# GpSimd's large prologue work is put back, the last tiles are sorted into two groups of lists, and three batches of the final sum run beside the last tiles

**Trace summary.** The page is one execution under the profiler, slowest core; times in us unless marked ns, Lnnn a source line. Parts: engine busy times, 40 slices in busy tenths (PEclk is TensorE's granted clock), DMA queues, the critical chain, the costliest instruction groups (busy, mean ns, idle before and its releaser), DMA issues.

```text
span 338.9 us, 7215 instructions
## 1 busy us (share of the span) xinstructions
PE 256.9 (76%) x2286; PEld 146.6 (43%) x2287; DVE 224.6 (66%) x567; ACT 157.5 (46%) x273; POOL 176.1 (52%) x306
## 2 busy tenths in 40 slices
PE   5945868886999898979978287977599999996000
PEld 3613423332434343423433065755377767775000
DVE  5599899995889888978936048574345545553380
ACT  2332466664796678657687042411123323232032
POOL 8991755553363767465762603565533333435091
PEclk9989899997999999979999879997889999999655
DMA  6356024331022322232100300122311211110633
GB/s 178 96 120 165 21 58 108 94 93 38 3 68 67 84 80 84 75 89 62 41 19 24 94 11 16 49 65 94 113 55 49 61 42 50 44 34 25 187 91 93
DMA packets 32785, 24.07 MB, mean 71 GB/s; under 512 B 5604, under 2 KB 31687, under 8 KB 32728
## 3 DMA queue, kind: packets, MB, share of 16 engines
q1 hardware_dynamic: 28784, 18.55, 20.5%
q0 software_dynamic: 2624, 4.47, 4.2%
q10 hardware_dynamic: 1344, 0.62, 0.8%
HBM read 10.56 MB, written 6.80 MB: 51 GB/s over the span
## 4 chain that ended last, share of the span: by engine, by line
PE 48%; DVE 30%; issue 6%; another core or an unknown queue 5%; ACT 3%; DMA 3%; POOL 2%; SPq 0%; ACTq 0%; POOLq 0%; DVEq 0%
PE slot L1528 13%; DVE negm L955 11%; PE pvo L1544 7%; PE pvo L1295 6%; PE slot L1277 4%; PE slot L1536 3%; PE slot L1257 3%; DVE early L938 3%; PE slot L1250 2%; DVE stats L971 2%; PE misc L1303 2%; ACT Pt L824 2%; DMA Qs<-chosen_scratch 1%; PE misc L1521 1%
## 5 line engine op out<-in xcount | busy, mean ns | idle before, releaser
L955 DVE TENSOR_REDUCE negm<-slot 128x2 f32<-128x1024 f32 (+2 forms) x96 | 96.2, 1041 | 17.6 <-PE slot L1257 14.0
L824 ACT ACTIVATE Pt<-slot 128x1024 f32<-128x1024 f32 (+1 forms) x96 | 81.4, 880 | 38.7 <-PE slot L1277 32.7
L692 POOL DMA_INDIRECT chosen_scratch<-Pt x39 | 38.2, 979 | 62.9 <-ACT Pt L872 59.8
L577 POOL TENSOR_SCALAR_AFFINE_SELECT Pt<-Pt 128x512 f32<-128x512 f32 x56 | 35.9, 649 | 41.7 <-ACT Pt L824 41.6
L1528 PE MATMUL slot<-GUW,Pt 128*128 x156 | 56.4, 486 | 0.0
L1295 PE MATMUL pvo<-Pt,V 128*9 128x128 f32 (+3 forms) x512 | 48.0, 447 | 3.7 <-issue 2.7
L1126 DVE COPY Pt<-slot 128x256 f32<-128x256 f32 x39 | 16.5, 423 | 40.3 <-PE slot L1536 35.4
L872 ACT ACTIVATE Pt<-pvo,Pt 128x128 f32<-128x128 f32 x39 | 14.3, 367 | 59.7 <-PE pvo L1544 43.2
L1277 PE MATMUL slot<-Qs,Ks 64*128 64x512 bf16 (+3 forms) x256 | 32.5, 307 | 11.6 <-DVE negm L955 11.3
L603 POOL DMA_INDIRECT rows_scratch<-rows,place x32 | 31.7, 989 | 16.6 <-DVE place L1029 9.0
L1544 PE MATMUL pvo<-DW,Pt 128*128 (+1 forms) x234 | 33.9, 282 | 4.8 <-ACT Pt L872 3.9
(11 more groups left out here) (222 smaller groups left out, 384.9 us busy)
## 6 DMA issues: line engine op xcount, KB each, us to landing
Pt<-rows_scratch SPq DMA_DIRECT2D x39, 65.0 KB
Qs<-chosen_scratch SPq DMA_DIRECT2D x8, 256.0 KB, 4.9
Qs<-early SPq DMA_DIRECT2D x12, 128.0 KB, 2.7
Qs<-DW SPq DMA_DIRECT2D x12, 128.0 KB, 2.4
Ks<-DW SPq DMA_DIRECT2D x12, 128.0 KB, 2.4
GUW<-in_L_ffn_gate_proj_dram SPq DMA_DIRECT2D x8, 176.0 KB
GUW<-in_L_ffn_up_proj_dram SPq DMA_DIRECT2D x8, 176.0 KB
Ks<-early SPq DMA_DIRECT2D x9, 128.0 KB, 2.8
```

The source lines that it names most:

```text
L577: pool.affine_select(out=v, in_=v, compare_op=ALU.is_ge, fill=0.0, base=0, pattern=[[0, HQ], [1, P]], channel_multiplier=-1).then_inc(sele ...
L692: pool.indirect_dma_start(chosen_scratch, bass.IndirectOffsetOnAxis(xg[:, ring, C:C + 1].bitcast(U32), 0), ys[:, ring % OUT_RING, :], None ...
L824: act.activation(p_view(g % 2, kb)[:, h0:h0 + heads, :].rearrange("p (c a) q -> p a c q", a=2), t_view(u, k_slot(g, u)), ACT.Exp, scale=SC ...
L955: dve.tensor_reduce(negm[:, g % 2, :, h0 // 2:(h0 + heads) // 2, qb], s_view(u, q_slot(g, u)), AX_X, ALU.max, negate=True).then_inc(max_do ...
```

**Starting point.**

- median of 3 runs: 339.32 us (338.37 to 340.75)
- profiled execution: 340.66 us, span in the trace 338.9 us
- granted TensorE clock, mean: 0.925
- busy over the span: PE 256.9 us (76%), DVE 224.6 (66%), POOL 176.1 (52%), ACT 157.5 (46%)
- chain that ended last: PE 48%, DVE 30%, issue 6%, another core or an unknown queue 5%, ACT 3%, DMA 3%

**Reference program.**

```python
x = layernorm(x + attention(x))      # 16 heads of 8 features, causal, LoRA added to both projections
x = layernorm(x + experts(x))        # router: softmax, top 2 of 8; an expert is 128 -> 352 -> 128, silu(gate) * up
```

**Modification.**

- **Prologue.** POOL clears no stack before DVE has split batches 0 and 1 (`low_out[1]` at 2). The stack of batch 1 is cleared by ACT (two activations with a zero column spread over 2048 columns), between its copies of `xT`. The value and input biases move to later steps, and `residual` waits for its own batch's bias alone; DVE's wait for all four is gone.
- **Tables.** `tables(1)` stands ahead of the first tile, with `old_tiles()` behind it. The last phase has 16 lists in place of 8: first what is left of the eight experts' rows of batches 0 to 2, then the rows of batch 3. So tiles 0 to 30 (`OLD_TILES` = 31) hold every row of batches 0 to 2.
- **End.** SP loads the results of batches 0 to 2 when tile 30's scatter has landed, those of batch 3 at the end in halves, the second by ACT's queue. All additions are on DVE; it does batches 0 to 2 as soon as its last tile is done. The last half batch is stored from ACT's queue.

The core of the diff (the last steps of the prologue and of the loop, and the tables without their unchanged arithmetic):

```diff
+    OLD_TILES = (2 * (B - 1) * T + E * (P - 1)) // P
+    LISTS = 2 * E
-    POOL_ADDS = (1, 2, 3)
...
+            for j in range(OLD_TILES - RING, OLD_TILES):
+                sp.wait_ge(y_scattered[j % RING], 16 * (j // RING + 1))
+            for b in range(B - 1):
+                for j in range(2):
+                    sp.dma_start(back[:, b, j], chosen[j, :, b * TB:(b + 1) * TB, :]).then_inc(back_loaded[b], 16)
             for r in range(RING):
                 sp.wait_ge(y_scattered[r], 16 * len(range(r, ET, RING)))
-            for b in range(B):
-                for j in range(2):
-                    sp.dma_start(back[:, b, j], chosen[j, :, b * TB:(b + 1) * TB, :]).then_inc(back_loaded[b], 16)
+            sp.sem_inc(rows_done, 1)
+            for j in range(2):
+                sp.dma_start(back[:, B - 1, j, 0:TB // 2], chosen[j, :, (B - 1) * TB:B * TB - TB // 2, :]).then_inc(back_loaded[B - 1], 16)
...
-            for b in range(1, B - 1):
-                clear_stacks(pool, b)
-                load_ones(b)
+            load_ones(1)
...
                 split_max(g + 2)
                 if g < 4:
-                    add_bias(2)
+                    value_bias(3)
+                else:
+                    add_bias(g // 4)
...
                 if g < 4:
-                    add_bias(3)
+                    add_bias(0)
 
             pool.wait_ge(late_loaded, 16 * LATE_DMAS)
+
+            pool.wait_ge(low_out[1], 2)
             value_bias(0)
-            add_bias(0)
-            add_bias(1)
+            clear_stacks(pool, 2)
+            load_ones(2)
             split_max(0)
-            value_bias(1)
             clear_stacks(pool, B - 1)
             load_ones(B - 1)
             split_max(1)
...
+            add_bias(B - 1)
             for n in (6, 7):
                 scatter_rows(B - 3, n)
...
-            for b in POOL_ADDS:
-                pool.wait_ge(back_loaded[b], 32)
-                xb = X[:, b * TB:(b + 1) * TB, :].rearrange("p t c -> p (t c)")
-                pool.tensor_tensor(xb, xb, back[:, b, 0].rearrange("p t c -> p (t c)"), ALU.add).then_inc(first_added, 1)
-                last_deviation(b - 1)
-            for b in range(max(POOL_ADDS), B):
+            for b in range(B):
                 last_deviation(b)
...
+            def clear_second():
+                act.wait_ge(ident0, 2)
+                for stack in (Qs, Ks):
+                    flat = stack[:, QPB:2 * QPB].rearrange("p g c t -> p (g c t)").bitcast(F32)
+                    last = act.activation(flat, pick[:, 0:1].broadcast_to([P, QPB * T]), ACT.Copy)
+                last.then_inc(cleared[1], 1)
+
             copy_xT(0)
+            clear_second()
             copy_xT(1)
...
             def residual(b):
 
+                dve.wait_ge(xb_ready, b + 1)
                 dve.wait_ge(proj_full, b + 1)
...
-            dve.wait_ge(xb_ready, B)
             dve.wait_ge(lists_ready, 1)
             for g in range(4, G - 2):
                 step(g)
             step(G - 2)
             tables(0)
             step(G - 1)
+            tables(1)
+            old_tiles()
...
-                    if s == 1:
-                        tables(1)
...
+            for b in range(B - 1):
+                add_old(b)
                 if b:
                     shift(b - 1)
+            shift(B - 2)
+            add_last()
             shift(B - 1)
```

More of the change, by code:

```diff
@@ L902, in _ @@
                 last.then_inc(norm2, 1)
+            act.wait_ge(rows_done, 1)
+            for j in range(2):
+                act.dma_start(back[:, B - 1, j, TB // 2:TB], chosen[j, :, B * TB - TB // 2:B * TB, :]).then_inc(late_back, 16)
+            for b in range(B):
+                normed2(b)
+            half = slice(B * TB - TB // 2, B * TB)
+            act.wait_ge(last_half, 1)
+            act.dma_start(out_tiles[:, half, :], X[:, half, :]).then_inc(out_stored, 16)
         @block.vector
@@ L1030, in place_rows, with whole_tiles @@
                                          op0=ALU.mult, op1=ALU.add).then_inc(place_ready, 1)
-            def tables(p):
-                first, n = TILES_FROM[p], TILES_FROM[p + 1] - TILES_FROM[p]
-                ends_all = p == PHASES - 1
-                past_p, pastn_p = past[:, 0:n, :], pastn[:, 0:n, :]
-                expert_p, first_p, behind_p = expert_f[:, 0:n], first_f[:, 0:n], behind[:, 0:n]
-                dve.wait_ge(counted, p + 1)
-                link(dve.scalar_tensor_tensor(out=over[:, :, :], in0=steps16[:, :, :], scalar=0.0 if ends_all else float(P - 1),
+            def whole_tiles(out, p, rounding):
+                link(dve.scalar_tensor_tensor(out=over[:, :, :], in0=steps16[:, :, :], scalar=float(rounding),
@@ L1160, in expert_step, with add_results, add_old, add_last @@
                         tables(2)
-            copy_xT(0, 0)
-            expert_steps(dve, expert_step)
+            def add_results(b, t0, t1):
+                for j in range(2):
+                    tiles = X[:, b * TB + t0:b * TB + t1, :]
+                    link(dve.tensor_tensor(tiles, tiles, back[:, b, j, t0:t1], ALU.add))
+            def add_old(b):
+                dve.wait_ge(back_loaded[b], 32)
+                add_results(b, 0, TB)
+                statistics(X[:, b * TB:(b + 1) * TB, :], mv2[:, b])
+            def add_last():
+                b = B - 1
+                for semaphore, t0, t1 in ((back_loaded[b], 0, TB // 2), (late_back, TB // 2, TB)):
+                    dve.wait_ge(semaphore, 32)
+                    add_results(b, t0, t1)
+                statistics(X[:, b * TB:(b + 1) * TB, :], mv2[:, b])
             def shift(b):
```

111 lines of the change are left out of this document (64 added, 47 removed).

**After the run.** The edit saved 5.1% of the run time.

The changed kernel takes 321.41 us (median of 4 runs, 320.87 to 322.04); the kernel before, on the same chip, 338.85 (4 runs). The ratio is 0.949, 95% interval 0.943 to 0.955. The profiled execution took 321.58 us with a span of 319.8, granted clock 0.928. Forecast: 321.6. The spans of the two traces differ by 19.1 us and the medians by 17.4, as the profiled execution before (340.66) lay 1.8 above its median.

The account below looks back on a forecast made before the run. No engine bounds the whole, so each part was priced in its own stage. Gains of 6.8 + 3.2 + 0.1 + 7.6 = 17.7 us from the profiled 340.66 gave 323.0, or 321.6 as median; range 317.5 to 327.5.

Parts of the forecast that it names:

- Adding the bounds: The prediction's statement that, with the terms' bounds added, the forecast case alone covers 318.5 to 325 us.
- Prologue, 6.8: Up to the first row maximum: with POOL silent DVE's casts cost 0.43 us each, gaining 6.8 us, bounds 5.5 and 8.0.
- the path that was named: In the prologue: SP's last key part issued at 18.4 to 19.9, first scores 2.3 us later, at 20.7 to 22.2.
- Biases that move into steps 6 and 10: Input biases, 1.8 us each, lie where POOL waits for exponentials, so they cost nothing as long as those pauses stand.
- The wait for four biases, 3.2: At step 4: removing DVE's wait for all four output biases gains 3.2 us, bounds 0.2 and 3.6.
- Rival 1: At step 4: the removed wait comes back as another, 3.0 of the 3.2 us stay, total 324.6; chance 12%.
- Tables, 1.6 and 1.5: In the tile loop: moving `tables(1)` ahead of the first tile gains 1.6 us; longer `tables(2)` costs 1.5 us.
- Rival 3: Ahead of the first tile: the standstill holds DVE itself, 4.6 us of table work falls behind it, total 326.2; chance 10%.
- End, 7.6: After the tiles: early loads and additions of batches 0 to 2 gain 7.6 us, bounds 6 and 8.5.
- Rival 4: Last eight tiles: slower, as traffic of the new loads stops the engines' signals, +34.6 us, total 356; chance 3%.
- Rival 2: In the prologue: casts slow only partly because of POOL, 5.1 of 8.8 us stay, total 326.7; chance 7%.
- 5 and 6: Rivals: no change, gains given back, 338 to 341 us, 3%; better, PE's clock stays at 2.4 GHz, 316 to 318, 6%.

Follow-up runs that it names:

- bias_later: The changed kernel with the input biases of batches 1 and 2 added one step later, behind the selections of steps 7 and 11: 316.35 us, ratio 0.936.
- old_prologue: The changed kernel with POOL's order of the kernel before in prologue and biases, and no clear on ACT: 323.32 us, ratio 0.962.
- wait_only: The kernel before with one edit, each residual waiting for its own batch's bias instead of DVE waiting for all four: 334.01 us, ratio 0.985.
- tables_in_loop: The changed kernel with `tables(1)` and `old_tiles()` put back into step 1 of the tile loop: 321.88 us, ratio 0.950.
- old_end: The changed kernel with SP's, POOL's, ACT's and DVE's code of the end as in the kernel before: 325.99 us, ratio 0.965.
- paced_later: The changed kernel with biases one step later and POOL's eight scatters of batch 2's rows in pairs, each waiting for a tile's transposition: 312.18 us, ratio 0.931.

**Why the prediction was right, point by point.**

The time was right to 0.2 us, the mechanisms mostly, the sizes of five stretches not; that their errors cancel is luck. Against the forecast, 0.8 us were lost in the prologue and 2.1 in step 7, and 1.2 were won in step 4, 0.8 in step 11 and 2.8 at tiles 11 to 15. The range was not what "Adding the bounds" says: the terms' bounds as they stand add up to 317.6 to 327.5, not to 318.5 to 325.

- **Prologue, 6.8: measured 6.0** at the first maximum, and 5.2 to 7.3 in the eight kernels that have this prologue. The casts and the clears came as priced, and so did the path that was named: SP's last key part landed at 21.25, which allowed scores within "20.7 to 22.2". Wrong was to take it as the only path. In the changed kernel's trace DVE's splits began 1.3 us earlier, ACT's transfer issues grew from 2.00 us to 3.87, and batch 2's projections, behind them and at the lower clock, ended at 22.4. In five of the eight kernels the key parts were the last after all.
- **"Biases that move into steps 6 and 10 [...] Nothing, as long as those pauses stand": this step failed.** In step 7 the argument looked at POOL's own pauses and at who waits for POOL, and not at DVE, which shares something with it, although the same prediction rested its largest term on that sharing. 0.8 us on DVE became 2.1 through PE's clock, which fell in four of the seven traces with both operations slow. In step 11 the pause itself was not there: the bias pushed POOL's selection and scatters back, and DVE idled 1.6 us more. bias_later, which undoes both, gives 5.1 us (4.4) in all, of which 2.1 in step 7 and 1.6 in step 11 can be placed. Whether the late selection or the scatters beside DVE's wait make up the 1.6 was not tried.
- **Step 11, nothing: -0.8.** That is 1.5 lost to the bias, and 2.3 that the kernel before had lost and the changed kernel did not: in the kernel before one of DVE's two small operations stood 0.05 us behind POOL's selection, took 0.62, and the clock was 0.83. old_prologue, with no bias in this step either, has 0.17, 1.00 and 8.94 us for 11.26.
- **The wait for four biases, 3.2: measured 4.35**, by wait_only too, above the upper bound of 3.6. The pause of 3.02 was read, and not that DVE's next maxima stood behind a PE that started late: the next row maximum gained 1.2 more (3.1, then 4.3). Rival 1 fell.
- **Tables, 1.6 and 1.5: measured 1.8 and 1.3.** `tables(2)` takes DVE 5.85 us for 4.51. Rival 3 fell: the table work ran at its usual speed in the standstill. tables_in_loop shows no net gain, for the reason given there.
- **Tiles 11 to 15, nothing: -2.8.** The stretch took 16.6 and 17.4 in the two kernels with the old prologue, tables and end, and 11.3 to 15.2 in the twelve others. It lies beside POOL's two scatters for each of tiles 5 to 8. Which of the edits shortened it was not tried.
- **End, 7.6: measured 7.6**, 6.9 in old_end. Rival 4 fell: 79 GB/s beside the last tiles cost nothing, while the row of POOL's scatters does hold the engines.
- Rival 2 fell: with POOL silent no cast was slow, in any of the kernels. So did 5 and 6; the mean granted clock, 0.928 for 0.925, hardly rose.

**What to carry to other kernels.**

Work that is taken from GpSimd's busy time must be placed against VectorE's instructions as well as against GpSimd's pauses: one step's shift of two additions was worth 5 us here, 2.1 of it by way of DVE and the clock and 1.6 by way of what stands behind the addition on GpSimd. Break up long rows of indirect transfers by waits on the progress of those who need the engines, but count when the last of them is wanted. And when one cause of a prologue is gone, look for the next path that was almost as long: here two took turns from one kernel to the next. A stretch that a single trace shows can move by 1 or 2 us with nothing changed in it, so lay several kernels' traces side by side before a cause is named.

**What the runs showed of the hardware.**

- DVE's cast from float32 to bfloat16, SBUF to SBUF, 0.43 us alone, is held beside GpSimd's arithmetic, mostly over several instructions: 3.57 us beside 2 memsets, 4.92 beside 32. It ends 0.28 or 0.29 us behind the end of one of them. Where it gets in ahead of another, that one takes longer (a memset 2.08 for 1.82, a tile of the input bias 0.63 for 0.44); otherwise GpSimd's memsets keep their 1.82 us. GpSimd issuing transfers does not hold the cast (0.43 to 0.50). Small operations of DVE on SBUF are held too: 128x4 elements took 0.47 to 0.67 for 0.16 beside the bias or the selection. Reductions of PSUM (1.23) and DVE's reciprocal (0.18) beside the bias are not held.
- Eight indirect transfers of GpSimd in a row, 0.3 us apart, hold up results on their way from PE to other engines. In the changed kernel a PE result of about 178 reaches ACT at 185.89, 8.11 us idle, and DVE's chain of its own instructions runs on undisturbed. DVE's next copy, of a result that PE had ended some 7 to 8.5 us before, comes 0.1 to 1.8 us behind the end of the last transfer in all eleven kernels with the unbroken row (1.4 in paced_later, behind six); ACT's first exponential comes between 5.6 us before that end (tables_in_loop) and 0.2 behind it. Why signals between engines are held was not found.
- The granted clock after the same pause is not the same: PE busy 1.38 and 1.40 of 3 us in two kernels, 0.72 for the next 6 us in one and 1.00 in the other.
